# Dealing the first loads of an attention and feed-forward block differently over two DMA queues

## The chip, the cores and the metric

The kernel runs on the 8 cores of one Trainium2 chip. Every core computes one of the 8 batch entries; the cores exchange nothing. The metric is the device time in microseconds of the slowest core. The median of 3 runs of the kernel before is 55.4 us (55.38 to 55.48).

## The reference

Per batch entry x is 1024 tokens by 128 features, all float32. A vector `c` and the modulation weights give six rows of 128.

```python
mod = silu(c) @ wmod            # shift a, scale a, gate a, shift b, scale b, gate b
ga, gb = sign * maximum(abs, 0.25)
h = layernorm(x) * (1 + ca) + sa
x = x + ga * attention(h)       # one head of 128, causal in blocks of 1024 tokens, q = h Wq' + bq, k, v
h = layernorm(x) * (1 + cb) + sb
x = x + gb * spikes(square(relu(h Wfc')) Wproj')   # five thresholded steps
```

Only the first part matters here: the layer norm of x, the first modulation (shift a and scale a) and the weights of the queries.

## The kernel before

A core's 1024 tokens are 8 tiles of 128, and two tiles are a chunk, so x has chunks 0 to 3. There is one program per engine, written out by hand in order; engines wait for each other on semaphores, and each waits only at its own next instruction. The bank of PSUM that each product of TensorE (PE) uses comes from a list, `STEPS`.

**The loads.** Eight loads are issued at the start, four from SyncE (SP) and four from ScalarE (ACT), each engine with its own DMA queue:

- SP: `first_sb` (136 KB: chunk 0 of x, `c` and two biases), x chunk 1 (128 KB), x chunk 3 (128 KB), `wfc_sb` (256 KB)
- ACT: `query_sb` (256 KB), x chunk 2 (128 KB), `value_sb` (320 KB), `wproj_sb` (256 KB)

`query_sb` holds four 128x128 matrices: Wq, Wk, and the weights of shift a and scale a, which the program calls `mod_a_sb`. `value_sb` holds the weights of the second modulation and of the gates, and Wv. Each load covers 128 partitions; a row of it is 1 KB per partition for an x chunk, 2 KB for `query_sb`, `wfc_sb` and `wproj_sb`, 2.5 KB for `value_sb`. ACT's computing instructions stand behind its four issues.

**The head of the program.** The steps that the prediction follows are these.

- PE: `keep_busy(10)` (ten products of constants, 128x512, line 349, whose results nobody reads), `q_weight` (M = Wq' Wk, line 378, waits for `query_sb`), `keep_busy(2)`, `modulation_a` (line 355, waits for `silu_wide` and `query_sb`), `keep_busy(6)`, `t1(0)` (transposes of chunk 0 normalised, line 404), a column of bias that needs M and shift a (lines 386 and 387), `t1(1)`, `modulation_b` (lines 370 and 355, waits for `value_sb`), `t1(2)`, a bias sum, `query(1)`, `query(0)`, `t1(3)`, `query(2)`, and then the first score product `score(3)`, which is the first 128x512 product of `key_h` and `q_h` (line 302).
- VectorE (DVE): statistics of chunk 0 (line 788), three small steps that end in `silu_wide` (line 763, from the exponential that ACT makes of `c`), statistics of chunks 1 and 2, `modulation_a` (reads the product of line 355), normalise chunk 1 (line 804), statistics of chunk 3, normalise chunk 2, `key_low_part(1)`, `modulation_b` (reads the products that wait for `value_sb`), normalise chunk 3, on which `t1(3)` waits.
- ACT: `silu_exp` (line 569), two small steps, two copies of M (`m_h` line 579, `m_sb` line 583), normalise chunk 0, copies of the keys.
- GpSimd (POOL): reciprocal deviation of chunk 0 (line 1023), `m_low_part` (line 1080, waits for `m_sb`), reciprocal deviations of chunks 1, 2 and 3.

The rest of the program (scores, softmax, attention, feed-forward, thresholds) needs no load that is not long there.

Of the kernel before, what the change touches and what calls it, by code (L numbers as in the profile page):

```python
# [44 lines left out]
def build(nc, first, x_rest, for_query, for_value, w_fc_t, w_proj_t, out):  # L45
# [46 lines left out]
    def part_rows(o):  # L92
        first, n = PARTS[o]
        return slice(first, first + n)
# [18 lines left out]
    ]  # L113
    STEP_NUMBER = {step: i for i, (step, _) in enumerate(STEPS)}

    def banks_of(step):
# [14 lines left out]
    with ctx:  # L131
        def sb(name, shape, dt=F32):
            return ctx.enter_context(nc.sbuf_tensor(name, shape, dt))

        def sem(name):
            return ctx.enter_context(nc.semaphore(name))

        def sems(name, n=NC):
            return [sem(f"{name}{i}") for i in range(n)]
# [13 lines left out]
        query_sb = sb("query_sb", [P, 4, D])  # L153
        wq_sb, wk_sb, mod_a_sb = query_sb[:, 0, :], query_sb[:, 1, :], query_sb[:, 2:4, :]
# [48 lines left out]

        psum = ctx.enter_context(nc.psum_tensor("psum", [P, BANKS, BANK], F32))

        query_loaded, value_loaded = sem("query_loaded"), sem("value_loaded")
        fc_loaded, proj_loaded = sem("fc_loaded"), sem("proj_loaded")
        x_loaded = sems("x_loaded")
        stored = sem("stored")
# [60 lines left out]
        def x_chunk(c):  # L270
            if c == 0:
                return first_sb[:, 0:2 * D].rearrange("p (t d) -> p t d", d=D)
            return x_sb[:, CHUNKS[c][0] - 2:CHUNKS[c][0] - 2 + CHUNKS[c][1], :]

        @block.sync
        def _(sp):
            def store(o):

                sp.wait_ge(output_step[o], NUM_STEPS + 1)
                sp.dma_start(out[:, part_rows(o), :], y_out[:, part_rows(o), :]).then_inc(stored, 16)  # L280

            sp.dma_start(first_sb[:, :], first).then_inc(x_loaded[0], 16)
            sp.dma_start(x_chunk(1), x_rest[0]).then_inc(x_loaded[1], 16)
            sp.dma_start(x_chunk(3), x_rest[2]).then_inc(x_loaded[3], 16)
            sp.dma_start(wfc_sb[:, :], w_fc_t).then_inc(fc_loaded, 16)
            store(2)
            store(4)
            store(1)
            store(0)
            store(3)  # L290
            store(6)
            store(5)

            sp.wait_ge(stored, 16 * NO)

        @block.tensor
        def _(pe):
# [40 lines left out]
            def free_bank(step):  # L338

                for user in earlier_users(step):  # L340
                    pe.wait_ge(*last_reader(user))
                return bank(step)

            def keep_busy(n, step):


                dst = free_bank(step)
                for _ in range(n):
                    mm(dst[:, 0:BANK], warm[:, 0:P], warm[:, :], start=True, stop=True)  # L349

            def columns_of(dst, weights, parts):


                for n, j in enumerate(parts):
                    last = mm(dst[:, n * P:(n + 1) * P], weights[:, j, :], silu_wide[:, :], start=True, stop=True)
                last.then_inc(step_done, 1)

            def modulation_a():

                dst = free_bank(("MODA",))  # L360
                pe.wait_ge(silu_step, 4)
                pe.wait_ge(query_loaded, 16)
                columns_of(dst, mod_a_sb, (SCALEA, SHIFTA))

            def modulation_b():
# [8 lines left out]
            def q_weight():  # L374

                dst = free_bank(("M",))
                pe.wait_ge(query_loaded, 16)
                mm(dst[:, 0:D], wq_sb, wk_sb, start=True, stop=True).then_inc(step_done, 1)
# [112 lines left out]

            keep_busy(10, ("M",))
            q_weight()
            keep_busy(2, ("MODA",))
            modulation_a()
            keep_busy(6, ("T1", 0))
            t1(0)
# [63 lines left out]
        def _(act):  # L561
# [122 lines left out]
                                     relu[c][:, own, :].rearrange("p j t -> p (j t)"), ACT.Square)\  # L684
                    .then_inc(act2_ready[c], 1)

            act.dma_start(query_sb[:, :, :], for_query).then_inc(query_loaded, 16)
            act.dma_start(x_chunk(2), x_rest[1]).then_inc(x_loaded[2], 16)
            act.dma_start(value_sb[:, :, :], for_value).then_inc(value_loaded, 16)
            act.dma_start(wproj_sb[:, :, :], w_proj_t).then_inc(proj_loaded, 16)  # L690
# [500 lines left out]
```

## Time and profile before

| what | value |
|---|---|
| median of 3 runs | 55.4 us |
| profiled execution, its own time | 55.63 us |
| span from its first to its last instruction, slowest core | 53.8 us |
| spans of the 8 cores | 52.8 to 53.8 us |
| busy: PE, DVE, ACT, POOL | 47.1, 42.2, 29.2, 24.8 us |
| chain that ended last: PE, DVE, DMA | 52%, 23%, 14% of the span |

The span is what the profile's views cover; the 1.8 us between it and the execution's own time lies around it. Times in the views count from the span's start on each core. "Landing" of a load is the time from its issue until its semaphore has its full count. The chain that ended last follows the work back from the last instruction, at each step to what released it. PE's busy time holds the `keep_busy` products.

### The profile page before, as it was taken

What the parts mean: (1) busy time and instruction counts of PE and PEld (TensorE: products, weight loads), DVE (VectorE), ACT (ScalarE), POOL (GpSimd) and SP (SyncE); (2) the same over time, 40 slices, a digit from 0 to 9 for tenths busy, and PEclk for the clock granted to TensorE, in tenths of its full rate; (3) what the DMA queues carried; (4) which work ended last, traced back from release to release, by engine and by line L of the source; (5) the groups of instructions that cost most, each with busy time, mean ns of one, the idle gap of its engine ahead of it and who ended that gap; (6) DMA issues with size and microseconds to landing.
All of it is one profiled execution on the core that took longest, in us unless ns stands there. A gap on an engine that the chain in (4) does not pass through costs nothing.

```text
span 53.8 us, 1133 instructions; the slowest of 8 cores (52.8 to 53.8 us)
## 1 busy us (share of the span) xinstructions
PE 47.1 (88%) x346; PEld 40.7 (76%) x346; DVE 42.2 (78%) x147; ACT 29.2 (54%) x67; POOL 24.8 (46%) x53
## 2 busy tenths in 40 slices
PE   4999966898999999999999999999999999996000
PEld 2336634695788779999999979999999999995000
DVE  0036593997999779999995898899776999999940
ACT  0095819466997865954030690706999867900000
POOL 6606472499988697000056771688100500333300
PEclk9999999999999999999999999999999999999995
DMA  0597982000000000000000000000000000321131
GB/s 0 148 289 151 254 273 94 15 0 0 0 0 6 18 0 0 0 0 0 0 0 0 0 18 0 0 0 0 0 0 0 0 0 0 104 55 48 56 90 49
DMA packets 2166, 2.25 MB, mean 42 GB/s; under 512 B 240, under 2 KB 1648, under 8 KB 2160
## 3 DMA queue, kind: packets, MB, share of 16 engines
q1 hardware_dynamic: 1584, 1.19, 8.5%
q10 hardware_dynamic: 576, 0.98, 5.8%
q8 instruction: 3, 0.05, 0.4%
q14 instruction: 3, 0.02, 0.1%
HBM read 1.65 MB, written 0.52 MB: 40 GB/s over the span
## 4 chain that ended last, share of the span: by engine, by line
PE 52%; DVE 23%; DMA 14%; issue 4%; SPq 1%
PE psum L456 15%; DVE count L883 15%; DMA x_sb<-x_rest 14%; PE psum L434 7%; PE psum L302 7%; PE psum L304 6%; PE psum L303 6%; PE psum L488 3%; PE psum L444 3%; DVE z L804 3%; DVE y_out L891 2%; PE psum L464 1%; PE psum L428 1%; DVE stats L788 1%; DVE h L857 1%
## 5 line engine op out<-in xcount | busy, mean ns | idle before, releaser
L883 DVE SCALAR_TENSOR_TENSOR count<-psum,count 128x128 f32<-128x128 f32 (+1 forms) x35 | 8.7, 300 | 0.9 <-PE psum L488 0.6
L456 PE MATMUL psum<-values,probs_t 128*128 128x128 f32 x72 | 8.9, 276 | 0.1
L456 PEld LDWEIGHTS psum<-values,probs_t 128*128 128x128 f32 x72 | 8.4, 192 | 0.3 <-issue 0.3
L646 ACT ACTIVATE probs<-psum,neg_max 128x512 f32<-128x512 f32 (+7 forms) x8 | 5.9, 753 | 4.3 <-DVE neg_max L820 4.3
L488 PE MATMUL psum<-wproj_sb,act 128*128 128x128 f32 x64 | 7.9, 277 | 0.0
L488 PEld LDWEIGHTS psum<-wproj_sb,act 128*128 128x128 f32 x64 | 7.5, 192 | 0.0
L1109 POOL TENSOR_TENSOR count<-x,gb_inverse 128x128 f32<-128x128 f32 x8 | 3.7, 467 | 7.7 <-DVE x L843 7.7
L349 PE MATMUL psum<-const-bfloat16-1.0 128*128 128x512 bf16 x18 | 6.2, 498 | 0.8 <-PEq L1184 0.8
L820 DVE TENSOR_REDUCE neg_max<-psum 128x1 f32<-128x512 f32 (+7 forms) x8 | 5.8, 742 | 0.6 <-PE psum L428 0.6
L676 ACT ACTIVATE relu<-psum 128x512 f32<-128x512 f32 x8 | 4.7, 596 | 2.9 <-PE psum L304 2.5
L302 PE MATMUL psum<-h_h,wfc_h 128*128 128x256 f32 x16 | 4.9, 308 | 0.0
L434 PE MATMUL psum<-ident,probs 128*128 128x128 f32 x36 | 4.8, 273 | 0.0
L349 PEld LDWEIGHTS psum<-const-bfloat16-1.0 128*128 128x128 bf16 x18 | 2.1, 121 | 3.5 <-issue 3.0
L302 PE MATMUL psum<-key_h,q_h 128*128 128x512 f32 (+3 forms) x12 | 4.6, 383 | 0.0
L304 PE MATMUL psum<-h_l,wfc_h 128*128 128x256 f32 x16 | 4.5, 281 | 0.0
L303 PE MATMUL psum<-h_h,wfc_l 128*128 128x256 f32 x16 | 4.5, 280 | 0.0
L1116 POOL TENSOR_TENSOR y_out<-count,gb_row 128x128 f32<-128x128 f32 x4 | 1.8, 455 | 5.4 <-DVE count L883 5.4
L304 PE MATMUL psum<-key_l,q_h 128*128 128x512 f32 (+3 forms) x12 | 4.1, 342 | 0.0
L303 PE MATMUL psum<-key_h,q_l 128*128 128x512 f32 (+3 forms) x12 | 4.1, 341 | 0.0
L1023 POOL TENSOR_TENSOR rstd<-var,minus_half 128x2 f32<-128x2 f32 x4 | 2.8, 702 | 2.7 <-DVE var L795 2.6
L434 PEld LDWEIGHTS psum<-ident,probs 128*128 128x128 f32 x36 | 4.0, 141 | 0.0
L843 DVE SCALAR_TENSOR_TENSOR x<-psum,row_rec,x_res 128x128 f32<-128x128 f32 x8 | 2.8, 350 | 1.3 <-PE psum L456 0.8
(112 smaller groups left out, 109.5 us busy)
## 6 DMA issues: line engine op xcount, KB each, us to landing
out<-y_out SPq DMA_DIRECT2D x6, 64.0 KB, 1.6
value_sb<-for_value ACTq DMA_DIRECT2D x1, 320.0 KB, 7.7
query_sb<-for_query ACTq DMA_DIRECT2D x1, 256.0 KB, 3.1
x_sb<-x_rest SPq DMA_DIRECT2D x2, 128.0 KB, 6.2
wfc_sb<-w_fc_t SPq DMA_DIRECT2D x1, 256.0 KB, 7.9
wproj_sb<-w_proj_t ACTq DMA_DIRECT2D x1, 256.0 KB, 8.5
first_sb<-first SPq DMA_DIRECT2D x1, 136.0 KB, 2.8
x_sb<-x_rest ACTq DMA_DIRECT2D x1, 128.0 KB, 5.0
```

What stands on the lines that cost most here:

```text
L302: mm(dst, a_h, b_h, start=start, stop=False)
L303: mm(dst, a_l, b_h, start=False, stop=False)
L304: return mm(dst, a_h, b_l, start=False, stop=stop)
L349: mm(dst[:, 0:BANK], warm[:, 0:P], warm[:, :], start=True, stop=True)
L434: last = nc.tensor.transpose(dst[:, (kt % BLOCKS) * P:(kt % BLOCKS + 1) * P], probs[t][:, kt * P:(kt + 1) * P], ident[:, :])
L456: last = mm(dst[:, 0:D], probs_t[t][:, kt, :], values[:, kt, :], start=kt == 0, stop=kt == t)
L488: last = mm(dst[:, i * P:(i + 1) * P], act2[c][:, j, own], wproj_sb[:, j, :], start=j == 0, stop=j == NF - 1)
L646: nc.scalar.activation(dst, src, ACT.Exp, bias=neg_max[:, t:t + 1], accum_out=row_sum[:, t:t + 1])\
L676: nc.scalar.activation(relu[c][:, u * n:(u + 1) * n, :].rearrange("p j t -> p (j t)"), src[:, 0:n * width(c)], ACT.Relu).then_inc(relu_rea ...
L820: v.reduce_max(neg_max[:, t:t + 1], src, AX.XY if len(src.shape) == 3 else AX.X, negate=True)\
L883: v.scalar_tensor_tensor(count[:, own, :], src, thetas[n], count[:, own, :], ALU.is_gt, ALU.add).then_inc(output_step[o], 1)
L1109: g_.tensor_tensor(count[:, t, :], x1[:, t, :], gb_inverse[:, :], ALU.mult).then_inc(count_begun[t], 1)
```

## The change

Four edits. x chunk 1 leaves SP's queue and becomes ACT's first load. The load of `query_sb` is cut into two of 128 KB, with rows of 1 KB: Wq and Wk stay on ACT's queue as its second load, and the first modulation's weights become SP's second load, with a semaphore of their own, `mod_a_loaded`. `modulation_a` on PE waits for that one. The two products of constants between `q_weight` and `modulation_a` are gone. ACT issues five loads and SP four.

```diff
-        query_loaded, value_loaded = sem("query_loaded"), sem("value_loaded")
+        query_loaded, mod_a_loaded, value_loaded = sem("query_loaded"), sem("mod_a_loaded"), sem("value_loaded")
...
             sp.dma_start(first_sb[:, :], first).then_inc(x_loaded[0], 16)
-            sp.dma_start(x_chunk(1), x_rest[0]).then_inc(x_loaded[1], 16)
+            sp.dma_start(mod_a_sb, for_query[:, 2:4, :]).then_inc(mod_a_loaded, 16)
             sp.dma_start(x_chunk(3), x_rest[2]).then_inc(x_loaded[3], 16)
...
                 dst = free_bank(("MODA",))
                 pe.wait_ge(silu_step, 4)
-                pe.wait_ge(query_loaded, 16)
+                pe.wait_ge(mod_a_loaded, 16)
                 columns_of(dst, mod_a_sb, (SCALEA, SHIFTA))
...
             keep_busy(10, ("M",))
             q_weight()
-            keep_busy(2, ("MODA",))
             modulation_a()
...
-            act.dma_start(query_sb[:, :, :], for_query).then_inc(query_loaded, 16)
+            act.dma_start(x_chunk(1), x_rest[0]).then_inc(x_loaded[1], 16)
+            act.dma_start(query_sb[:, 0:2, :], for_query[:, 0:2, :]).then_inc(query_loaded, 16)
             act.dma_start(x_chunk(2), x_rest[1]).then_inc(x_loaded[2], 16)
```

## Rows read from the trace of the kernel before

**Rows 1.** The page's head, and spans and granted clock of two cores.
```profile
span 53.8 us, 1133 instructions; the slowest of 8 cores (52.8 to 53.8 us)
...
core 1: 53.4 us, clock 0.997
...
core 3: 53.8 us, clock 0.985
```
**Rows 2.** Chain that ended last, core 3: start us, us, what.
```profile
1.63 7.58 DMA x_sb<-x_rest
...
9.22 0.49 DVE stats L788 x2
...
12.55 0.41 PE psum L404 x2
```
**Rows 3.** Timeline of PE, first score product: core 3, then core 6.
```profile
13.37 0.39 PE L302 MATMUL psum<-key_h,q_h 128*128 128x512 f32 x1
...
12.26 0.45 PE L302 MATMUL psum<-key_h,q_h 128*128 128x512 f32 x1
```
**Rows 4.** Chain that ended last, core 1.
```profile
0.73 4.21 DMA first_sb<-first
...
12.11 0.41 PE psum L404 x2
```
**Rows 5.** Chain that ended last, core 6.
```profile
1.65 7.26 DMA value_sb<-for_value
...
8.95 0.70 PE psum L370 x2
...
11.45 0.40 PE psum L404 x2
```
**Rows 6.** Chain that ended last, core 0.
```profile
0.76 4.43 PE psum L349 x10
...
5.62 0.75 PE psum L349 x2
...
6.81 1.31 PE psum L349 x6
```
**Rows 7.** Loads of core 1: KB, us from issue to landing.
```profile
value_sb<-for_value ACTq DMA_DIRECT2D x1, 320.0 KB, 6.4
query_sb<-for_query ACTq DMA_DIRECT2D x1, 256.0 KB, 4.5
...
wproj_sb<-w_proj_t ACTq DMA_DIRECT2D x1, 256.0 KB, 7.4
first_sb<-first SPq DMA_DIRECT2D x1, 136.0 KB, 4.2
...
DMA to landing us min/median/max: 4.9/5.1/5.3
```
**Rows 8.** Loads of core 3.
```profile
value_sb<-for_value ACTq DMA_DIRECT2D x1, 320.0 KB, 7.7
...
wproj_sb<-w_proj_t ACTq DMA_DIRECT2D x1, 256.0 KB, 8.5
```
**Rows 9.** The two queues of core 1, 0 to 10 us: packets, MB, share.
```profile
q1 hardware_dynamic: 576, 0.66, 32.3%
q10 hardware_dynamic: 576, 0.98, 32.0%
```
**Rows 10.** GB/s of core 1 in 40 slices of 0.25 us, 0 to 10 us.
```profile
GB/s 0 0 0 0 0 0 0 4 39 96 85 97 228 287 232 346 387 369 344 299 180 127 301 320 158 256 328 272 160 242 250 279 303 311 230 58 0 0 0 0
```
**Rows 11.** Timeline of ACT, core 3: behind its four issues.
```profile
2.61 1.28 ACT L569 ACT_TABLE_LOAD   x1 [2.61 <-issue]
```
**Rows 12.** Timeline of ACT and POOL, core 1.
```profile
5.98 0.27 ACT L583 ACTIVATE m_sb<-psum 128x128 f32<-128x128 f32 x1
...
6.96 0.45 POOL L1080 TENSOR_TENSOR m_l<-m_sb,m_h 128x128 fp32r<-128x128 f32 x1
```

## The prediction

> **What bounds the kernel now.** I read the spans of the cores first, because the slowest core is the time: they lie between 52.8 and 53.8 us, core 1 has 53.4 and core 3 53.8 [rows 1]. Then I read the chain that ended last, core by core, and looked for the place up to which the cores differ. Core 3 reaches its first score product at 13.37 us and core 6, with a span of 52.8, at 12.26 [rows 3]. From there to the end it is 40.4 and 40.5 us. So everything behind the first score product takes the same on these cores, and the difference is made in the first 13 us. What is won or lost there moves the end by as much.
>
> In the head, four different things end last:
>
> - On core 3 it is x chunk 3, issued at 1.63, whose statistics DVE starts at 9.22. The rest of DVE's order follows, and the transposes of chunk 3 start at 12.55 [rows 2].
> - On core 1 it is the very first load. `first_sb` takes until 4.94, and from there DVE works in one nearly unbroken stretch until the same transposes start at 12.11 [rows 4].
> - On core 6 it is `value_sb`: issued at 1.65, used at 8.95; the transposes of chunk 3 start at 11.45 [rows 5], 2.5 us behind that use.
> - On core 0 it is PE's own order, beginning with the ten products of constants [rows 6].
>
> So the question is when each load lands, core by core.
>
> **How the two queues share the engines.** Up to 10 us each queue of core 1 moved 576 packets, SP's with 0.66 MB and ACT's with 0.98 MB, at equal shares of the engines' time [rows 9]. Four loads on each make 144 packets a load: 128 rows and 16 small ones. The 136 KB of `first_sb` and the 256 KB of `query_sb`, issued together, land after 4.2 and 4.5 us [rows 7], nearly the same in spite of twice the bytes. That fits engines that take packets from the two queues in turns, so that the n-th loads of the two finish about together. In pairs, before: 392 KB; 256 KB (x chunks 1 and 2); 448 (x chunk 3, `value_sb`); 512. After: 264 (`first_sb`, x chunk 1); 256 (the modulation's weights; Wq and Wk); 256 (x chunks 3 and 2); 576 (`wfc_sb`, `value_sb`); 256 (`wproj_sb` alone).
>
> What a pair takes I read from core 1's landings [rows 7]. The x chunks need 4.9, 5.1 and 5.3 us from issues at 1.15, 1.16 and 1.62, so they land at 6.05, 6.25 and 6.9; the first pair landed at 4.9 and 5.2. The second pair, rows of 1 KB, took 1.0 us. `value_sb` landed at 1.65 + 6.4 = 8.05 and `wproj_sb` at 2.12 + 7.4 = 9.5: the last pair, 512 KB with rows of 2 KB, took 1.45. The slices agree: 387 to 299 GB/s while `query_sb` flows, 180 and 127 just behind it, 300 near the end [rows 10]. So rows of 1 KB run slower per byte, and a pair costs about 0.55 us + 0.45 per 256 KB. This is an estimate from two pairs.
>
> The Trainium skill (DMA: Bandwidth & Descriptors, "Issuing engines are not separate DMA queues") says that loads from both issuers run on the same 16 engines and interleave. By this rule, the trace agreeing with 4.2 and 4.5 us, a load's turn depends on what stands ahead of it in both queues. The same page's "Rules for kernel authors" advises one large transfer for many small ones, which speaks against cutting `query_sb`. By the slices above the trace agrees in direction.
>
> **The change, part by part.**
>
> *`first_sb` has a smaller companion.* The first pair goes from 392 to 264 KB: by the pair's price 0.2 to 0.25 us sooner, by bytes alone at 232 to 350 GB/s 0.37 to 0.55, and 0 if single slow first packets set it, as the slices of 39 to 97 GB/s before 3 us suggest. I take 0.25. On core 1 DVE's stretch starts as much earlier: span 53.15.
>
> *ACT issues one load more.* The table load, now at 2.61 for 1.28 us [rows 11], starts one issue later (they stand 0.48 us apart), so `silu_exp` can start at 4.35. Cover: it needs `first_sb`, which on core 1 lands at 4.7 even then, and DVE asks for the exponential 0.8 us behind that. 0 there; on cores where `first_sb` lands at 3.6, 0.1 us, bound 0.45. The later issues of x chunk 2 and `value_sb` stand behind 256 KB of queue: 0.
>
> *Wq, Wk and the modulation's weights are second.* They land one pair later than `query_sb` did, which has also become shorter: on core 1 between 5.2 and 6.05, I take 5.75. Then M is 0.5 us later. Behind it wait ACT's two copies of M and the normalising of chunk 0, and POOL's `m_l` with three reciprocal deviations, on which DVE's normalising waits. From the landing at 5.2 to the end of the copy `m_sb` it took 1.05 us [rows 12], so it ends at 6.8 where POOL, itself 0.25 sooner, comes to `m_l` at 6.7: 0.1 lost, and DVE reaches the normalising of chunk 1 last of all: 0. With 6.05 all 0.25 are eaten.
>
> *The two products of constants go.* Where PE's own order ends last they are worth 0.75 us [rows 6]. Where PE waits for the second loads they covered a wait, and give nothing. Cores 1 and 3 do not have them in their chains: 0.
>
> *x chunk 3 sooner, `value_sb` later.* Chunk 3 shares its turn with a load of 128 KB, not of 320. On core 3 its landing comes at 8.4 at best by 0.8 us, and then DVE's earlier work ends last: transposes at 11.7. `value_sb` comes one pair later by turns, 1.0 us or more. But it had already fallen behind its turn: on core 3 it landed at 9.35 and `wproj_sb` at 10.6 [rows 8]. After the change 256 KB follow it: 0.7 us at the pair's price, 0.95 at the last slices' rate. The end of all loads moves by 0 (bytes) to 0.3 us (one pair's fixed part, less what single flow saves). So on core 3 it lands between 9.65 and 10.2. I take 9.85, +0.5; ends 0 and 1.0.
>
> *Core 3, summed.* `value_sb` at 9.85, used 0.1 later as before, 2.5 us as on core 6 [rows 5]: transposes of chunk 3 at 12.45 instead of 12.55. `value_sb` takes over from chunk 3 as the last to end, and the core gains 0.1: span 53.7.
>
> **The sum.** Core 3 stays slowest in this execution: 53.8 - 0.1, and with the 1.83 us around the span (55.63 - 53.8) 55.53. But the profiled execution lies 0.23 above the median, which answers to a slowest span of 55.40 - 1.83 = 53.57, between core 1 and core 3. By core 3's term the median becomes 55.3, by core 1's 55.15. I forecast **55.2 us**. A measurement of this kernel can't tell less than about 0.2% (0.11 us) from no change.
>
> **Rivals.**
>
> *Nothing that counts moves (0.20): 55.4.* The late landings belong to single slow packets, the same 1.6 MB still flow, `first_sb` lands where it did. For it: 39 to 97 GB/s in the first slices. Against it: 1.0 us for one pair and 1.45 for another show that bytes count.
>
> *`value_sb` becomes the bound (0.22).* Strict turns and the pair's price put it 0.85 to 1.0 us later on core 3: used at 10.3 to 10.45, transposes at 12.8 to 12.95, +0.25 to +0.4: 55.65 to 55.8. It decides from 0.6 us of delay on core 3 (9.35 + 0.6 + 0.1 + 2.5 = 12.55). For it: equal packets, and 144 packets more in all. Against it: core 1's `value_sb` may come 1 us later without being last, since PE comes to it at 9.3 anyway.
>
> *TensorE's faster clock comes later (0.08).* On core 0 the ten products of constants take 0.443 us each, the level of 1.2 GHz, and the last six 0.218, the level of 2.4 GHz [rows 6]; the level rose at about 6.2 us, behind an engine without a gap. Now PE idles between 5.19 and the landing of Wq and Wk, up to 0.86 us. If the level then stays low through the modulation's four products and the six of constants, that is 1.3 + 0.4 us, of which DVE's slack covers some 0.7: +1.0, 56.4. The Trainium skill says that activity releases the clock from its lower default (TensorE: Matmul & The Clock Gate, "The HAM clock gate"); core 0's rise agrees. Against it: PE is as busy as before up to 5.19.
>
> *Late M (0.07).* Wq and Wk beyond 6.3 us on a slow core: `m_l` and all of POOL's order are late, +0.2: 55.6.
>
> *The forecast's case (0.43)*: 55.2, own range 54.95 to 55.3.
>
> **Range and chances.** Faster: the forecast's case but for its upper edge, 0.40, and a little of the first rival, 0.04: 0.44. Same: 0.22. Slower: 0.34, from `value_sb`, the clock, M. The range reaches down to 54.9 (`first_sb` 0.5 us sooner) and up to 55.8 (`value_sb` at 1.0): the clock's case and a few in a hundred on either side lie outside.
>
> **What would show it.** Right: `first_sb` 0.25 us sooner on cores that had it late; x chunk 3 there before DVE needs it on all cores; `value_sb` within 1 us before `wproj_sb`; PE waiting for `value_sb` on the slowest core; 40.5 us from the first score product to the end. Wrong: `m_l` behind 7.2 us; the six constants at 0.44 us each; a first score product behind 13.4. The prediction fails if the loads' spread from run to run is larger than the 0.2 us that it rests on, or if `value_sb` on the slowest core comes over 0.6 us later.

## The result, and the profile after

The kernel became slower. Beside each other on the same chip, four timed executions each, the kernel before took 55.41 us (55.38 to 55.48) and the changed one 57.11 us (57.01 to 57.41). The ratio is 1.0314, with a 95% interval of 1.0274 to 1.0354, so +1.7 us where -0.2 was forecast; the time lies outside the range. Ratios in this text leave out executions over 1.5% above the fastest of their kernel and those with a whole die slowed; one late core can also make an execution late, so the single times stand beside the ratios where that matters.

The spans of four cores of the changed kernel, which answer to [rows 1]:

```profile
core 0: 54.2 us, clock 0.984
...
core 3: 55.0 us, clock 0.996
core 4: 54.2 us, clock 1.000
core 5: 53.3 us, clock 1.000
```

The profiled execution took 57.08 us. Its first score product starts on core 3 at 14.54 us (13.37 in [rows 3]) and on core 0 at 13.64. From there to the end it is 40.5 us on both, as before. So the head still makes the difference, and three things are new in it.

**First: VectorE waits for x chunk 2.** This is the chain that ended last on core 0 of the changed kernel: start us, us, what.

```profile
1.65 6.38 DMA x_sb<-x_rest
8.05 0.49 DVE stats L788 x2
...
12.82 0.41 PE psum L404 x2
```

and this is DVE's timeline on the same core, with the idle time before an instruction and its releaser in brackets:

```profile
5.39 0.48 DVE L788 BATCH_NORM_STATS2 stats<-x_sb 128x6 f32<-128x128 f32 x2
...
8.05 0.49 DVE L788 BATCH_NORM_STATS2 stats<-x_sb 128x6 f32<-128x128 f32 x2 [1.76 <-DMA x_sb<-x_rest]
...
9.51 0.48 DVE L788 BATCH_NORM_STATS2 stats<-x_sb 128x6 f32<-128x128 f32 x2
```

The reader is to see that chunk 1 (5.39) and chunk 3 (9.51) are read without a wait, and that chunk 2 costs 1.76 us between them. The same wait stands on all 8 cores: chunk 2's statistics start between 6.62 (core 5) and 8.15 us (core 4). Before, they started between 5.88 and 7.35 and waited for the load on none, since it had landed by 6.4 at the latest. On core 0, before:

```profile
5.88 0.48 DVE L788 BATCH_NORM_STATS2 stats<-x_sb 128x6 f32<-128x128 f32 x2
```

From that start to the first score product it is 5.6 us wherever nothing else comes last: 6.84 to 12.43 on core 4 and 7.35 to 12.93 on core 1 before, 8.05 to 13.64 on core 0 and 8.15 to 13.75 on core 4 after. So each tenth that chunk 2 is late there is a tenth of that core's span.

**Second: TensorE's clock.** The timeline of PE on core 3, the slowest:

```profile
0.76 4.43 PE L349 MATMUL psum<-const-bfloat16-1.0 128*128 128x512 bf16 x10 [0.76 <-PEq L1184]
6.03 0.80 PE L378 MATMUL psum<-query_sb 128*128 128x128 f32 x2 [0.84 <-DMA query_sb<-for_query]
6.62 1.06 PE L355 MATMUL psum<-silu_wide,query_sb 128*128 128x128 f32 x4
7.47 2.77 PE L349 MATMUL psum<-const-bfloat16-1.0 128*128 128x512 bf16 x6
...
14.54 0.40 PE L302 MATMUL psum<-key_h,q_h 128*128 128x512 f32 x1
```

and the same two steps on this core in the kernel before:

```profile
4.73 0.38 PE L378 MATMUL psum<-query_sb 128*128 128x128 f32 x2
...
5.82 1.47 PE L349 MATMUL psum<-const-bfloat16-1.0 128*128 128x512 bf16 x6
```

PE now idles 0.84 us until Wq and Wk are there. Behind that M takes 0.80 us instead of 0.38, and the six products of constants take 2.77 instead of the 1.47 that they took on every core before. In the chain they are 2.56 us, 0.43 each, which is the level of 1.2 GHz. (The granted clock reads 1.00 in these slices all the same, so here the durations tell the level, not the column.) The chain of core 3 runs through them:

```profile
1.15 4.83 DMA query_sb<-for_query
...
6.03 0.80 PE psum L378 x2
6.82 0.85 PE psum L355 x4
7.68 2.56 PE psum L349 x6
```

Chunk 2's statistics started at 7.31 on this core; with 5.6 us behind them the first score product would have come at 12.9. The gap and the slow level behind it cost this core 1.6 us.

The gap alone does not decide it. Core 0 idled longer, and its constants were fast:

```profile
6.15 0.49 PE L378 MATMUL psum<-query_sb 128*128 128x128 f32 x2 [1.16 <-DMA query_sb<-for_query]
...
7.18 1.48 PE L349 MATMUL psum<-const-bfloat16-1.0 128*128 128x512 bf16 x6
```

So were those of core 4, which idled 0.86 us. Their first ten products of constants took 4.23 and 3.75 us, against 4.43 on core 3 with all ten at the slow level. So on cores 0 and 4 the level had risen before the gap began, and on core 3 it had not.

**Third, and small: `value_sb`.** It lands between 9.0 and 9.8 us, before between 7.7 and 9.4. It ends last on cores 5 and 7, the two on which chunk 2 came soonest, here core 5, which answers to [rows 5]:

```profile
2.12 7.27 DMA value_sb<-for_value
9.43 0.70 PE psum L370 x2
```

The first score product stands at 12.73 there, 0.4 us later than on this core before, but about a microsecond ahead of cores 0 and 4.

The two queues of core 0 up to 10 us, and what they moved in slices of 0.25 us, to be held against [rows 9, 10]:

```profile
GB/s 0 0 0 0 0 0 0 30 138 271 329 254 177 291 328 254 127 107 92 66 70 201 170 197 315 293 246 242 252 369 317 334 324 363 219 107 98 8 0 0
...
q10 hardware_dynamic: 720, 0.98, 33.2%
q1 hardware_dynamic: 576, 0.66, 32.4%
```

The same slices of the same core in the kernel before:

```profile
GB/s 0 0 0 0 0 0 17 157 258 249 350 243 218 324 295 225 258 209 184 107 80 80 117 86 219 317 338 277 352 297 363 322 205 180 148 82 33 0 0 0
```

The bytes are the same and ACT's queue has 144 packets more, as foretold. Both kernels have a stretch in which the rate falls to about 100 GB/s and below, from 4.75 to 6 us before and from 4 to 5.25 us after. Before, four loads had landed or nearly so ahead of its end (`query_sb` at 4.1, chunk 2 at 5.4); after, Wq and Wk (6.1) and chunk 2 (8.0) land behind it.

### The profile page after: what moved, and what is told of

It is laid out like the page before. It is cut to its first block, busy times and chain, and to the rows that moved or that the text cites. A ratio compares the mean times of both kernels' runs of the same rounds, so it can differ in the third digit from the quotient of the medians.

```text
span 55.0 us, 1130 instructions; the slowest of 8 cores (53.3 to 55.0 us)
## 1 busy us (share of the span) xinstructions
PE 48.5 (88%) x344; PEld 41.3 (75%) x344; DVE 42.2 (77%) x147; ACT 28.9 (53%) x67; POOL 24.8 (45%) x53
## 3 DMA queue, kind: packets, MB, share of 16 engines
q1 hardware_dynamic: 1584, 1.19, 9.0%
## 4 chain that ended last, share of the span: by engine, by line
PE 59%; DVE 20%; DMA 9%; issue 4%; ACT 2%; ACTq 1%
PE psum L456 15%; DVE count L883 14%; DMA query_sb<-for_query 9%; PE psum L434 7%; PE psum L302 7%; PE psum L304 6%; PE psum L303 6%; PE psum L349 5%; PE psum L444 3%; PE psum L488 3%; DVE z L804 2%; ACT key_h L623 2%; PE psum L355 2%; DVE y_out L891 1%; PE psum L378 1%
## 5 line engine op out<-in xcount | busy, mean ns | idle before, releaser
L349 PE MATMUL psum<-const-bfloat16-1.0 128*128 128x512 bf16 x16 | 7.2, 631 | 0.8 <-PEq L1184 0.8
L826 DVE COPY probs_t<-psum 128x512 f32<-128x512 f32 (+3 forms) x7 | 3.8, 568 | 0.0
```

The source lines that it names most:

```text
L826: v.tensor_copy(probs_t[t][:, h * BLOCKS:h * BLOCKS + n, :], src[:, 0:n * P].rearrange("p (k q) -> p k q", q=P))\
```

## The experiments

Each was run beside the kernel before on its chip. "First score" is the start of the first score product.

**`split`: the cut alone.** Everything as before, but `query_sb` comes as two loads, both on ACT's queue, so that x chunk 2 becomes ACT's third load. Both runs of constants stay.

```diff
-            act.dma_start(query_sb[:, :, :], for_query).then_inc(query_loaded, 16)
+            act.dma_start(query_sb[:, 0:2, :], for_query[:, 0:2, :]).then_inc(query_loaded, 16)
+            act.dma_start(mod_a_sb, for_query[:, 2:4, :]).then_inc(mod_a_loaded, 16)
             act.dma_start(x_chunk(2), x_rest[1]).then_inc(x_loaded[2], 16)
```

> The kernel before with query_sb cut into its two halves, both on ACT's queue, first and second; x chunk 1 stays second on SP's queue, and the two products of constants stay. Queue theory: x chunk 2 becomes ACT's third load behind 256 data packets instead of 128 and lands at 7.4 us or later instead of 6.1 to 6.3, DVE waits for it, ratio 1.008 to 1.015. Clock theory alone: Wq and Wk land first and early, TensorE has no idle gap, ratio 0.997 to 1.003.

Ratio 1.030 (1.0253 to 1.0347); 56.86, 57.01, 57.1, 56.6 us. The cut, with the place that chunk 2 loses by it, gives the whole loss, twice what was expected. `first_sb` and `query_sb` came early (M at 4.25 to 4.98), but x chunk 2 landed from 6.4 to 8.8 us, and seven of eight cores waited for it. Core 3's chain:

```profile
1.65 7.16 DMA x_sb<-x_rest
8.82 0.48 DVE stats L789 x2
```

First score at 14.42, exactly 5.6 behind. Core 4 was slower still although its chunk 2 came at 7.91. Its granted clock (columns: stretch, sum and PE's busy time with its count, clock, DMA share, GB/s):

```profile
9.00:10.00 1.00, 0.96 (x7) 1.00 0.07 27
10.00:11.00 1.00, 1.00 (x7) 0.65 0.00 0
11.00:12.00 1.00, 1.00 (x7) 0.50 0.00 0
12.00:13.00 1.00, 1.00 (x6) 0.50 0.00 0
13.00:14.00 1.00, 1.00 (x8) 0.65 0.00 0
```

and what PE did ahead of it and in it:

```profile
7.22 0.38 PE L404 MATMUL psum<-ident,z 128*128 128x128 f32 x2
9.04 0.35 PE L386 MATMUL psum<-shift_ab,m_sb 128*128 128x1 f32 x2 [1.44 <-DVE shift_ab L769]
...
13.02 0.41 PE L302 MATMUL psum<-key_h,m_h 128*128 128x256 f32 x1
```

`shift_ab` stands behind chunk 2's statistics in DVE's order, so a late chunk 2 idles PE as well. Here PE idled for 1.44 us, and then the level fell to 1.2 GHz for about 3 us: a product of 256 columns took 0.41 us (0.29 on core 3, which kept the faster level), and the first score came at 14.35, 0.84 behind the 5.6 us rule. On core 3 of the same execution PE idled for 1.74 us and kept the faster level. So such a gap makes the fall possible, not certain.

This fall can be traced into executions without a profile, by the mean granted clock of each core. On the nine cores whose profile shows a fall in the head (in `split` and the runs below) it is 0.921 to 0.969; on the three late cores of `b8` and the changed kernel whose level only rose late it is 0.990 to 0.996. No other profiled core is under 0.974, and none of the kernel before under 0.975 in the 38 executions beside the experiments. In the three executions of the changed kernel that have no profile the slowest core has 0.968, 0.988 and 0.965. So in two of the four executions the slowest core most likely lost the level again, behind a wait like this one, and did not get it late as core 3 did.

**`whole`: the new order without the cut.** ACT: x chunk 1, `query_sb` whole, x chunk 2, `value_sb`, `wproj_sb`; SP: `first_sb`, x chunk 3, `wfc_sb`; both runs of constants stay.

```diff
-            sp.dma_start(x_chunk(1), x_rest[0]).then_inc(x_loaded[1], 16)
+            act.dma_start(x_chunk(1), x_rest[0]).then_inc(x_loaded[1], 16)
```

> The order of the change without the cut: ACT issues x chunk 1, the whole of query_sb, x chunk 2, value_sb, wproj_sb; SP issues first_sb, x chunk 3, wfc_sb. The two products of constants stay. query_sb lands second, at 5.5 to 6.2 us, so TensorE idles as in the changed kernel. Clock theory: one late-clock core per execution, ratio 1.02 to 1.03. Queue theory (bytes and packets ahead decide): x chunk 2 stands behind x chunk 1 and query_sb, 256 data packets, and lands at 7.3 us or later: ratio 1.01. If it is the cut alone that costs (1 KB rows of a 2 KB pitch), x chunk 2 lands by 6.8 and the ratio is below 1.005.

59.7, 59.82, 59.77 and 57.81 us, against 55.25 in the middle for the kernel before. `query_sb` as a whole second load landed as late as 7.3 us. Core 1's chain:

```profile
1.15 6.17 DMA query_sb<-for_query
...
7.37 0.80 PE psum L377 x2
8.16 0.85 PE psum L348 x2
9.02 0.85 PE psum L354 x4
9.87 2.56 PE psum L348 x6
```

Both new costs at once: all cores wait for chunk 2, until 7.7 to 8.8 us, and on core 1 a gap of 2.18 us ahead of M is followed by constants at 0.43 us each. The order is worse without the cut than with it.

**`a12`: the changed kernel without the gap ahead of M.** The two products are put back, but ahead of `q_weight`.

```diff
-            keep_busy(10, ("M",))
+            keep_busy(12, ("M",))
             q_weight()
             modulation_a()
```

> The changed kernel with twelve products of constants ahead of the query weights' product instead of ten, so that TensorE stays busy until about 6.0 us and no longer idles while it waits for Wq and Wk. Clock theory (the slowest core of each execution is one where the idle gap left TensorE at the 1.2 GHz level until 9.6 us): no core is left that lies over a microsecond behind the others; slowest span about 54.2 us, ratio to before 1.010 to 1.018 instead of 1.031. Queue theory (only the later landings of x chunk 2 and value_sb cost): TensorE's idle time is harmless, the ratio stays near 1.03, or grows a little by the 0.85 us of added products.

Ratio 1.0123 (1.0078 to 1.0168); 55.87, 56.99, 57.18, 55.96 us. In the profile no core has slow constants behind M, which starts between 5.2 and 6.0 us. What is left is chunk 2, waited for on all cores, core 3 worst:

```profile
1.65 6.30 DMA x_sb<-x_rest
...
7.97 0.49 DVE stats L788 x2
```

First score at 13.56. The ratio rests on the two executions at 55.9 us: where the level neither rises late nor is lost again, chunk 2 is worth +0.7 of the +1.7 us. The other two still took 57 us, with slowest cores of 55.0 and 55.3 us. They have no profile; the core of 55.0 has a mean granted clock of 0.969, the mark of a fall, and that of 55.3 has 0.990, beside two cores of 54.5 and 54.9 with 0.969. So covering the gap ahead of M does not remove the wait for chunk 2, nor the falls that can follow it.

**`b8`: the gap alone.** The kernel before with two products fewer ahead of `q_weight`, no load touched.

```diff
-            keep_busy(10, ("M",))
+            keep_busy(8, ("M",))
```

> The kernel before with eight products of constants ahead of the query weights' product instead of ten: all loads as before, but TensorE idles from 4.3 us until query_sb lands (4.1 to 5.2 us). Clock theory: on at least one core in most executions the rise to 2.4 GHz comes a window late and that core's six later products of constants take 0.43 us each; slowest core +1 to +1.3 us, ratio 1.015 to 1.025. Queue theory: loads are as before, so nothing moves or it gains up to 0.4 us where TensorE's order was last; ratio 0.995 to 1.002.

56.45, 55.32, 55.38, 56.28 us; the ratio, over the two executions that it keeps, is 1.002 (0.9976 to 1.0065), but the other two are the point. Core 2 in the profiled one (56.45 us):

```profile
0.76 3.57 PE L349 MATMUL psum<-const-bfloat16-1.0 128*128 128x512 bf16 x8 [0.76 <-PEq L1184]
4.85 0.80 PE L378 MATMUL psum<-query_sb 128*128 128x128 f32 x2 [0.52 <-DMA query_sb<-for_query]
5.44 1.06 PE L349 MATMUL psum<-const-bfloat16-1.0 128*128 128x512 bf16 x2
6.29 1.10 PE L355 MATMUL psum<-silu_wide,query_sb 128*128 128x128 f32 x4
7.19 2.67 PE L349 MATMUL psum<-const-bfloat16-1.0 128*128 128x512 bf16 x6
```

With every load where it was, a gap of 0.52 us is followed by the level of 1.2 GHz through M, the modulation and all eight constants, up to about 9.7 us. First score at 14.12 here and 13.97 on core 5, 11.9 to 12.8 on the other six. So such a core is 1.2 us or more behind the latest of the others, and the slowest of 8 cores is the time. Here too it is not certain: core 6 idled 0.65 us, and its six constants took 1.47.

**`no_two`: only the two products between M and the modulation taken out of the kernel before.**

```diff
             q_weight()
-            keep_busy(2, ("MODA",))
             modulation_a()
```

> The kernel before without the two products of constants between the query weights' product and the first modulation; no load is touched. The prediction priced them at 0.75 us where TensorE's order ends last and at nothing on the slowest core: ratio 0.996 to 1.001. If their absence leaves TensorE idle for long enough to delay its clock, 1.01 or more; TensorE waits for silu_wide there, 0.3 us at most, so the clock theory too expects no loss.

Ratio 0.998 (0.9948 to 1.0019), but of ten executions three took 56.73 to 56.74 us, each with a single core of 54.9 us, the other seven 54.97 to 55.39. None of the 18 executions of the kernel before beside them took over 55.6. So the two products may pay for themselves as cover for the clock. That is an inference, as the profiled execution was not one of the three: two of the late cores have a mean granted clock of 0.996, like the late core of the changed kernel whose level rose late, and the third has 0.967, the mark of a fall.

**`after_two`: the changed kernel with the two products back in their old place.**

> The changed kernel with the two products of constants put back between the query weights' product and the first modulation: only the fourth edit is undone. The idle gap ahead of the query weights' product stays, and x chunk 2 still lands late. Queue theory: nothing of the loss comes back, ratio 1.025 to 1.035, since PE waits for neither of them there. Clock theory by the length of all idle gaps: the two fill the short gap in front of the first modulation, so late-clock cores become rarer and the ratio falls to 1.015 to 1.02.

Ratio 1.0264 (1.0187 to 1.0341); 58.36, 57.53, 56.84, 56.28 us: nothing comes back that can be measured. In the profile no core's six constants were slow, but chunk 2 reached core 3 at 9.0 us, PE idled for 2.51 us and the level fell:

```profile
9.00:10.00 1.00, 0.00 (x0) 1.00 0.09 34
10.00:11.00 1.00, 0.85 (x7) 0.95 0.02 6
11.00:12.00 1.00, 1.00 (x5) 0.50 0.00 0
```

First score at 15.79, of which 14.6 is chunk 2 and 1.2 the clock.

The other runs ask why chunk 2 is late.

**`a12cont`: rows from separate tensors.** As `a12`, but Wq and Wk and the modulation's weights lie in HBM as two tensors, so that their rows of 1 KB no longer stand 2 KB apart (one of the two loads is shown).

```diff
-            act.dma_start(query_sb[:, 0:2, :], for_query[:, 0:2, :]).then_inc(query_loaded, 16)
+            act.dma_start(query_sb[:, 0:2, :], for_query).then_inc(query_loaded, 16)
```

> The kernel with twelve products of constants and the changed loads, whose two halves of query_sb now come from two tensors in HBM of their own, so that each is read in one piece and not as 1 KB out of every 2 KB. If the pitch costs, Wq and Wk and x chunk 2 land 0.5 us or more sooner and the ratio falls below 1.005. If the number of loads and packets ahead costs, nothing moves: x chunk 2 still lands at 6.6 to 8.0 us, ratio 1.010 to 1.018 as without this edit.

1.0115 (1.0043 to 1.0187) against 1.0123; chunk 2's statistics at 6.64 to 7.79 us, against 6.61 to 7.97. The spacing is not the cause.

**`a12late`: less behind chunk 2.** As `a12`, with `wfc_sb` issued only when `first_sb` has landed, and `wproj_sb` behind ACT's first steps.

```diff
+            sp.wait_ge(x_loaded[0], 16)
             sp.dma_start(wfc_sb[:, :], w_fc_t).then_inc(fc_loaded, 16)
...
-            act.dma_start(wproj_sb[:, :, :], w_proj_t).then_inc(proj_loaded, 16)
             silu_exp()
             scale_bq()
             bv_diagonal()
+            act.dma_start(wproj_sb[:, :, :], w_proj_t).then_inc(proj_loaded, 16)
```

> The kernel with twelve products of constants and the changed loads, with the two big late loads issued later: wproj_sb behind ACT's first three small steps (about 5 us), wfc_sb once first_sb has landed (about 4.2 us). The same loads stand ahead of x chunk 2. If loads queued behind it take engine time from x chunk 2, it lands 0.5 us or more sooner than 6.6 to 8.0 us and the ratio falls below 1.007. If its own place, third on its queue, sets the landing, nothing moves: 1.010 to 1.018.

1.0209 (1.0156 to 1.0261), above what either theory expected; 57.38, 56.1, 56.16, 56.51 us. Chunk 2's statistics start at 6.93 to 8.28 us, no sooner, and on core 3 of the profiled execution (57.38 us) PE then idled 1.98 us and the level fell. The edit reaches less far than its name: `wfc_sb` was issued at 3.4 to 3.8 us instead of 2.1, and `wproj_sb` at 3.5 to 3.9 instead of 2.6, both still well ahead of chunk 2's landing. So holding these loads back by 0.9 to 1.7 us does not bring chunk 2 sooner; that they take nothing from it at all isn't shown. **`late_wproj`** is the kernel before with only `wproj_sb` issued later, at 4.0 to 5.4 us: 1.003 (1.0004 to 1.0058), no gain either.

> The kernel before with wproj_sb issued behind ACT's three first small steps, about 2.5 us later; it is needed only near 38 us. ACT's table load starts 0.48 us sooner. If wproj_sb's packets slow the loads ahead of it, value_sb and x chunk 3 land sooner and it gains 0.2 to 0.5 percent: 0.995 to 0.998. If not, 0.998 to 1.002.

**`a12x12`: nothing critical third on ACT's queue.** As `a12`, with chunks 1 and 2 as one load of 256 KB, ACT's first.

```diff
-            act.dma_start(x_chunk(1), x_rest[0]).then_inc(x_loaded[1], 16)
+            act.dma_start(x_sb[:, 0:4, :], x_mid).then_inc(x_loaded[1], 16)
```

> The kernel with twelve products of constants and the changed loads, but x chunks 1 and 2 are one load of 256 KB with 2 KB rows, ACT's first; eight loads in all as before the change, and nothing of x stands third on ACT's queue. Queue theory: DVE never waits for x chunk 2, value_sb is third again and lands as before; the idle of DVE at 6.6 to 8.0 us is gone and the ratio falls to 0.997 to 1.005. If instead the total of bytes or the late Wq and Wk is what costs, it stays at 1.01 or above.

1.0071 (1.0033 to 1.0109) over 10 executions, of which one took 56.67 us by a single core of 54.5. DVE does not wait for chunk 2 any more, and the ratio is about half of `a12`'s above 1, though the two intervals overlap. In its place Wq and Wk land up to 6.46 us and M is late: core 0 has M at 6.5 and its first score at 13.38.

**`merged`: seven loads.** The kernel before with chunks 1 and 2 as one load of 256 KB, SP's second, and chunk 3 as ACT's second.

```diff
-            sp.dma_start(x_chunk(1), x_rest[0]).then_inc(x_loaded[1], 16)
+            sp.dma_start(x_sb[:, 0:4, :], x_mid).then_inc(x_loaded[1], 16)
...
-            act.dma_start(x_chunk(2), x_rest[1]).then_inc(x_loaded[2], 16)
+            act.dma_start(x_chunk(3), x_last).then_inc(x_loaded[3], 16)
```

> The kernel before with x chunks 1 and 2 in one load of 256 KB, second on SP's queue, and x chunk 3 second on ACT's: seven loads, and no chunk of x stands third. query_sb stays whole and first. Queue theory (place on the queue decides, not bytes): both land at 5.8 to 6.5 us, the stragglers of x chunk 3 at 7 to 9 us are gone, DVE's first wait is as long as for x chunk 1 now; ratio 0.993 to 1.002. If bytes decide, the 256 KB load lands at 6.8 or later, DVE waits for it, ratio 1.005 or above.

1.0135 (1.0095 to 1.0175). The merged load landed at 6.1 to 7.5 us. So a second load is late too when it carries 256 KB: place alone does not set it. And chunk 3 beside it, second on ACT's queue with the same 128 KB that chunk 2 had there, landed at 6.2 to 7.7 us instead of 5.4 to 6.4. So the bytes in the other queue count as well. Core 5, the latest, waited, its level fell (0.50 from 12 to 14 us), and its first score came at 14.87.

The sums over both queues fit that. In the kernel before, 648 KB in 576 packets are through when chunk 2 lands, at 6.1 us on the middle core. In `merged` it is 776 KB in 576 packets when chunk 3 lands, at 6.9. In the changed kernel it is 776 KB in 864 packets when chunk 2 lands, at 7.4. By this estimate, from one execution of each, the bytes ahead make over half of chunk 2's delay.

**`split_x2`: another load third.** As `split`, with x chunk 2 ahead of the modulation's weights.

```diff
             act.dma_start(query_sb[:, 0:2, :], for_query[:, 0:2, :]).then_inc(query_loaded, 16)
+            act.dma_start(x_chunk(2), x_rest[1]).then_inc(x_loaded[2], 16)
             act.dma_start(mod_a_sb, for_query[:, 2:4, :]).then_inc(mod_a_loaded, 16)
```

> The cut of query_sb alone, with x chunk 2 ahead of the first modulation's weights on ACT's queue: Wq and Wk, x chunk 2, modulation weights, value_sb, wproj_sb. Queue theory: x chunk 2 is second again and lands at 5.0 to 6.3 us, DVE does not wait for it; the modulation's weights are third and land at 6.5 to 8 us, and TensorE idles for them from about 5.4, so the first modulation is now 1 to 2 us late: ratio 1.015 to 1.03, with a late clock on some core. If a third load does not cost, everything lands by 6.8 and the ratio stays below 1.008.

59.93, 59.25, 59.65, 58.11 us, against 55.34 in the middle for the kernel before. Chunk 2, second again, lands at 4.3 to 5.6 us; the modulation's weights, now third, land at 6.3 to 8.7. Core 6, where PE idled 3.30 us for them and the level fell:

```profile
1.65 7.05 DMA query_sb<-for_query
...
8.84 1.19 PE psum L355 x4
10.03 2.56 PE psum L349 x6
```

Of these two loads of 128 KB, the one that is third on ACT's queue is the late one.

## Why the prediction was wrong

**The step that failed** is the sentence under "ACT issues one load more": "The later issues of x chunk 2 and `value_sb` stand behind 256 KB of queue: 0." Whether the later issue itself costs anything, no run tells. But chunk 2 also moved from second to third on its queue, and the prediction never asked, as it did for chunk 3, when it would land and when DVE would ask for it. The kernel before shows both. DVE asks at 5.9 to 7.4 us, and behind that question stand 5.6 us without slack. And the loads that were third before, chunk 3 and `value_sb`, landed at 6.9 us and later. By the prediction's own rule of turns chunk 2 would land where a third load lands.

**The term that was mis-sized** is the pair's price. By "0.55 us + 0.45 per 256 KB" the third pair would have ended at 5.75 + 1.0 = 6.75 us, just in time, so that asking would still have priced it at nearly nothing. Chunk 2 was used at 6.62 to 8.15 us, in the middle 7.4; `split` has 8.8 on one core. The price came from two pairs of core 1, and other rows of the kernel before speak against it. On core 3 the same second pair took 2.3 us (`query_sb` landed at 3.8, chunk 2 at 6.15), and on core 1 the third pair, which the price leaves out, took 1.8 (6.25 to 8.05) where it gives 1.34 for 448 KB. The spread between cores, up to 2.4 us in `split`, was not in it either. Against 6.75 the load was late by 0.7 us on a typical core and by 1.4 on the worst.

**The clock** was named as a rival at 0.08, with its mechanism: PE idles between 5.19 us and the landing of Wq and Wk. On core 3 of the profiled execution all its signs came: the six constants at 0.43 us each, a first score product behind 13.4, `m_l` at 7.38, behind 7.2. The price was +1.0 and is 1.6 on that core, about the 1.3 + 0.4 of the working without the 0.7 us of slack that was taken off. The argument against it, "PE is as busy as before up to 5.19", did not hold there. But it is one core of the four that idled for 0.29 us or more, and one execution of four by the trace; 0.08 was too low, and by how much is not known. The working also weighed it once, although the time is the slowest of eight cores.

What the prediction had nowhere is the second way to lose the level: PE idles again behind `shift_ab`, because chunk 2 is late, and the level falls after it had risen. It follows from the step that failed, and `split` has it without any gap ahead of M. The mean granted clocks of 0.968 and 0.965 put it on the slowest core of two executions of the changed kernel. So in three of the four executions +1.7 us is made of +0.7 from chunk 2 (`a12`) and about 1 us more from one core that gets the level late or loses it again. In the fourth, 57.13 us, the slowest core has 0.988, which leaves its cause open. The Trainium skill says that the level follows how busy the array has lately been (TensorE: Matmul & The Clock Gate, "The HAM clock gate"); `b8` agrees in direction, and so does the fall on core 4 of `split`, but 1.44 us of idling brought the fall there and 1.74 us on core 3 did not.

**The two products of constants** were priced at 0, "where PE waits for the second loads they covered a wait, and give nothing". `no_two` gives 0.998, so the price is right for the middle and wrong for the tail, 3 executions of 10 at about +1.4 us. In the changed kernel no gain is measured from them ahead of the modulation (`after_two`). With them ahead of M, no core of the profiled execution has slow constants behind it (`a12`).

**What held.** Everything behind the first score product takes 40.5 us. `first_sb` landed at 3.4 to 4.0 us instead of 3.6 to 4.9. Chunk 3 landed at 6.2 to 7.5 and nobody waited for it. The added 144 packets are there. Two landings were off without harm. On core 1 Wq and Wk came at 4.7 us, sooner than the bounds of 5.2 and 6.05; over all cores they came at 4.5 to 6.1. `value_sb` on core 3 landed at 9.3 where 9.85 was taken, at +0 the lower end of its bounds; on the others it came 0.3 to 2.0 us later than before, and the slowest cores waited for something later. The advice on one large transfer for many small ones (the Trainium skill, DMA: Bandwidth & Descriptors, "Rules for kernel authors") had been given no chance of its own; `split` shows at 1.030 what cutting one load of 256 KB cost here, though through the place of the load behind it and not through the cut load, which came early.

**What stays open.** Why the third load is so late, and so unevenly, is not settled. It isn't the spacing of rows (`a12cont`), and holding back the loads behind it does not help (`a12late`). The bytes ahead of it count, in both queues (`merged`). Whether the packets' number, other cores' traffic or something else makes the stretch at 100 GB/s and below, which the kernel before has as well, wasn't told apart. Executions without a profile show by their mean granted clock that the level was lost again; they do not show whether it rose late. No version was measurably faster than the kernel before; the nearest, `no_two`, has the tail.

## What to carry to other kernels

When a load is added to a queue or cut in two, list every load behind it, its old place and its new one, and for each the time at which its reader asks: read the landing of the new place from the loads that held that place before, with their spread over the cores and not from one. A wait in the head can also leave TensorE idle, and its clock may then stay at the lower level or fall back to it. So a product of constants that seems useless may be what keeps the slowest of eight cores fast; judge its removal by all execution times and not by the median.

## What the runs showed of the hardware beyond that

- The faster level can come late behind a short gap: with 0.52 and 0.86 us idle on cores 2 and 5 of `b8` and 0.84 on core 3 of the changed kernel, the products of 512 columns still took 0.43 us each up to 9 or 10 us. It need not: core 6 of `b8` idled 0.65 us, and cores 0 and 4 of the changed kernel 1.16 and 0.86, and their last six took 0.22 each. In the kernel before the last six took 0.22 each on all cores.
- It can be lost again: after 1.31 us of idling (core 5 of `merged`), 1.44 (core 4 of `split`), 1.98 (core 3 of `a12late`) and 2.51 (core 3 of `after_two`) the granted clock fell to 0.50 for about 3 us; after 1.19 (core 4 of the changed kernel), 1.34 (core 1 of `after_two`) and 1.74 (core 3 of `split`) it did not.
- A late rise cost 1.6 us on core 3 of the changed kernel, a fall 0.8 on core 4 of `split` and 1.2 on core 3 of `after_two`.
